# Four-layer network with routed experts on one core: the last layer's expert outputs are combined by indirect adding DMA transfers, and the spectral result stays in SBUF

**Profile.** How to read it: one execution, slowest core, us unless ns; L and a number is a source line. 1 busy time by engine, 2 the same in 40 slices (tenths; PEclk the granted TensorE clock), 3 DMA queues, 4 the chain that set the end, 5 groups by cost and what they waited for, 6 DMA issues and landing times. The chain is left out here.

```text
span 6995.8 us, 71504 instructions
## 1 busy us (share of the span) xinstructions
PE 5760.9 (82%) x24900; PEld 2947.8 (42%) x24900; DVE 3808.3 (54%) x8244; ACT 2692.6 (38%) x3560; POOL 1034.3 (15%) x720
## 2 busy tenths in 40 slices
PE   5886887767788888888869896799789867798998
PEld 3544544224322222222224343465455544455567
DVE  5775776114588888888843232555355557322221
ACT  3443443114376766667653232323223324010100
POOL 2332332004301111011111111000000000212112
PEclk8887888988799999999989998899899989899999
DMA  0000001655633233232311211000000013223245
GB/s 23 13 20 14 13 20 38 216 187 191 165 39 47 35 44 42 34 50 36 39 47 48 73 48 65 6 13 19 13 10 15 13 53 108 81 75 91 78 115 137
DMA packets 369011, 415.28 MB, mean 59 GB/s; under 512 B 25696, under 2 KB 342880, under 8 KB 368480
## 3 DMA queue, kind: packets, MB, share of 16 engines
q1 hardware_dynamic: 360608, 392.58, 22.7%
q0 software_dynamic: 6144, 16.79, 0.8%
q10 hardware_dynamic: 1920, 1.57, 0.1%
HBM read 289.75 MB, written 119.54 MB: 59 GB/s over the span
## 5 line engine op out<-in xcount | busy, mean ns | idle before, releaser
L1331 DVE TENSOR_REDUCE c1b_mx<-c1b_psum 128x1 f32<-128x512 f32 x2048 | 1281.5, 682 | 177.3 <-PE c1b_psum L1204 165.2
L1297 ACT ACTIVATE c1b_pT<-c1b_psum 128x1024 f32<-128x1024 f32 x1024 | 1038.0, 1029 | 508.5 <-PE c1b_psum L1240 479.5
L1204 PE MATMUL c1b_psum<-c1b_ks,c1b_qs 48*128 48x512 bf16 x2048 | 598.5, 405 | 168.5 <-DVE c1b_mx L1331 146.7
L1254 PE MATMUL c1b_psum<-c1b_pT,c1b_v 128*32 128x512 f32 x4096 | 590.0, 646 | 0.0
L1240 PE MATMUL c1b_psum<-c1b_qs,c1b_ks 51*128 51x512 bf16 x2048 | 506.0, 397 | 57.6 <-DMA c1b_qs<-c1b_mT 54.0
L1204 PEld LDWEIGHTS c1b_psum<-c1b_ks,c1b_qs 48*128 48x128 bf16 x2048 | 140.4, 94 | 934.8 <-DVE c1b_mx L1331 745.7
L2486 PE MATMUL d_psum<-d_xT,d_w 128*128 128x512 f32 x1024 | 446.2, 596 | 1.8 <-DVE d_xT L2505 1.8
L622 POOL TENSOR_TENSOR a_gm<-a_gm,a_t 128x512 f32<-128x512 f32 x240 | 323.7, 1349 | 155.2 <-DVE a_t L610 128.5
L610 DVE SCALAR_TENSOR_TENSOR a_t<-a_ex,a_bdt,a_psum 128x128 f32<-128x128 f32 x1024 | 278.7, 342 | 91.0 <-PE a_psum L588 41.8
L2513 ACT ACTIVATE d_gate<-d_psum 128x512 f32<-128x512 f32 x128 | 76.4, 597 | 629.1 <-PE d_psum L2486 629.1
L2486 PEld LDWEIGHTS d_psum<-d_xT,d_w 128*128 128x128 f32 x1024 | 196.0, 192 | 242.8 <-issue 242.1
(11 more groups left out here) (396 smaller groups left out, 9691.5 us busy)
## 6 DMA issues: line engine op xcount, KB each, us to landing
b_w<-in_w SPq DMA_DIRECT2D x64, 1024.0 KB, 10.1
scratch_qk_parts<-c1a_parts SPq DMA_DIRECT2D x64, 384.0 KB, 2.6
c_x<-scratch_x SPq DMA_DIRECT2D x48, 512.0 KB, 3.9
d_w<-in_w SPq DMA_DIRECT2D x48, 512.0 KB, 6.0
c1b_qs<-scratch_qk_parts SPq DMA_DIRECT2D x180, 128.0 KB
c1b_ks<-scratch_qk_parts SPq DMA_DIRECT2D x180, 128.0 KB
c_w<-in_w SPq DMA_DIRECT2D x16, 1024.0 KB, 8.1
scratch_x<-c_x SPq DMA_DIRECT2D x32, 512.0 KB, 2.9
```

The lines of the kernel that those rows point to most:

```text
L1204: last = nc.tensor.matmul(ps[:, bank, :], qs[rows, slot, head, m * P:(m + 1) * P], ks[rows, slot, head, :], start=True, stop=True)
L1254: last = nc.tensor.matmul(ps[32 * i:32 * i + 32, 7, :], v1[:, n % 2, m, head, :], pT[:, (4 * w + i) % RING, :], start=m == 0, stop=m == Q - 1,
L1297: prob_made(nc.scalar.activation(pT[:, t % RING:t % RING + 2, :], ps[:, bank:bank + 2, :], ACT.Exp, scale=HD ** -0.5))
L1331: tile_done(nc.vector.tensor_reduce(mx[:, g % 2, m, head % GH, half:half + 1], ps[:, bank, :], AX.X, ALU.max, negate=True))
```

**Starting point.**

- time, median of 3 runs: 6988.23 us (6979.53 to 6992.18)
- profiled execution: its own time, span: 6997.35 us, 6995.8 us
- busy: PE, DVE, ACT, POOL: 82%, 54%, 38%, 15% of the span
- granted TensorE clock, mean: 0.91
- selection products of `phase_e` (L2587): 1024 matmuls, 226.4 us busy
- gated products of `phase_d` (L2486): 1024 matmuls, 446.2 us busy
- indirect gathers of `phase_d`: 128 issues, 2.8 us median from issue to landing
- memory read, written: 289.75 MB, 119.54 MB

**Task.**

```python
def _L3_ffn_ref(hidden_states, router_w1, router_w2, w1, w2, w3):
    cap = CAPACITY                                   # ceil(512 * 2 / 16) = 64
    router_logits = jax.nn.silu(hidden_states @ router_w1) @ router_w2
    expert_probs = jax.nn.softmax(router_logits.transpose(0, 2, 1), axis=-1)
    expert_weights, token_indices = jax.lax.top_k(expert_probs, cap)
    expert_weights = expert_weights / (expert_weights.sum(-1, keepdims=True) + 1e-09)
    expert_inputs = jax.vmap(lambda h, i: h[i])(hidden_states, token_indices)
    gate = jax.nn.silu(jnp.einsum('becd,edf->becf', expert_inputs, w1))
    value = jnp.einsum('becd,edf->becf', expert_inputs, w2)
    expert_out = jnp.einsum('becf,efd->becd', gate * value, w3)
    weighted = expert_out * expert_weights[..., None]

    def combine(idx, vals):
        return jnp.zeros((s, d), vals.dtype).at[idx.reshape(-1)].add(vals.reshape(-1, d))
    return jax.vmap(combine)(token_indices, weighted)
...
xn = _layernorm(x, axis=-1)
s = _L3_attn_ref(xn, ...)      # spectral filter: projections and a decaying complex recurrence
g = _silu(_L3_ffn_ref(xn, ...))
x = x + s * g
```

**Change tried.** The output rows of an expert are multiplied by their weights as they leave PSUM and added to an accumulator `acc3` in memory by indirect transfers with an adding operation, eight of 128 rows for each expert. The additions of one expert wait until those of the expert before have landed, as two experts may pick the same token; within one expert no row comes twice. The accumulator is filled with zeros from SBUF in `phase_c4`. The spectral result is kept in SBUF (64 KB per partition) and no longer stored and loaded. `phase_e` has no TensorE work left: it loads the accumulator and `x3`, applies SiLU on ScalarE and the product and the sum on VectorE (on GpSimd before), with eight buffer slots and one step of lag. `phase_c4` and `phase_e` run all 16 batches in one unrolled pass without a loop. The gather for the expert after the next is issued behind the additions of the current expert.

```diff
-    with nc.Fori(0, count // per_pass) as g:
+    if count == per_pass:
         with nc.Block() as block:
             for job in jobs:
-                job.block, job.trip, job.b = block, g, g * per_pass + job.j
+                job.block, job.trip, job.b = block, 0, job.j
             pipeline(bodies, jobs, lag, newest_first)
         ph.clear()
+    else:
+        with nc.Fori(0, count // per_pass) as g:
+            with nc.Block() as block:
+                for job in jobs:
+                    job.block, job.trip, job.b = block, g, g * per_pass + job.j
+                pipeline(bodies, jobs, lag, newest_first)
+            ph.clear()
...
-SLOTS_E, LAG_E = 4, 2
+SLOTS_E, LAG_E = 8, 1
...
+            @block.gpsimd
+            def _(pool):
+                link(pool, G, nc.gpsimd.memset(zero[:, :], 0.0))
...
-                at["so"] = A(nc.scalar.copy(so[:, :, :], ps[:, b0:b0 + 2, :]))
+                A(nc.scalar.copy(keep["s3"][:, b, :, :], ps[:, b0:b0 + 2, :].rearrange("p a (q e) -> p (a q) e", q=2)))
...
                 sp.wait_ge(V.sem, at["pr"])
                 stored(sp.dma_start(d["probs3"][b], pr[:, :]), 16)
-                sp.wait_ge(A.sem, at["so"])
-                stored(sp.dma_start(d["s3"][b].rearrange("(q p) e -> p q e", p=P), so[:, :, :]), 16)
+                for q in range(Q):
+                    stored(sp.dma_start(d["acc3"][b, q * P:(q + 1) * P, :], zero[:, :]), 16)
...
-        loop = run_sequences(nc, ph, sequence, count, min(count, 8), LAG_C4, SLOTS_C4, newest_first=True)
+        loop = run_sequences(nc, ph, sequence, count, count, LAG_C4, SLOTS_C4, newest_first=True)
...
+                    for i, t in enumerate((keep["row_f"], keep["row_w"])):
+                        v = ps[part, i, 0:N * P].rearrange("p (b a e) -> p e b a", a=2, e=E3)
                         V(nc.vector.tensor_copy(t[part, :, :], v[:, :, :, h]))
...
+                s3=ph.sb("s3", [P, B, Q, DM]), row_w=ph.sb("row_w", [P, E3, B // 2]),
...
-        ph.pool_dma = x_in
-        V, T, stored = ph.counter("vector_done"), ph.counter("tensor_done"), ph.counter("stored")
+        added = [ph.counter(f"added{j}") for j in range(2)]
+        ph.pool_dma = x_in + added
+        V, T = ph.counter("vector_done"), ph.counter("tensor_done")
+        token_rows = d["acc3"].rearrange("b s e -> (b s) e")
...
                     for j in range(EU):
                         if 1 <= j < EU - 1:
                             weights(j + 1)
-                        for h in range(2):
-                            sp.wait_ge(out_done.sem, j * NP + NP // 2 * (h + 1))
-                            half = slice(NP // 2 * h, NP // 2 * (h + 1))
-                            for a in range(2):
-                                dst = d["eo3"][a::2, g * EU + j, :, :].rearrange("n c e -> c n e")[:, half, :]
-                                stored(sp.dma_start(dst, eo[a * CAP:(a + 1) * CAP, j % 2, half, :]), 16)
-                    sp.wait_ge(stored.sem, 64 * EU)
 
                 @block.vector
                 def _(dve):
                     V(nc.vector.tensor_copy(rix[:, :, :], keep["row_ix"][:, bass.ds(g * EU, EU), :]))
+                    link(dve, V, nc.vector.tensor_copy(rw[:, :, :], keep["row_w"][:, bass.ds(g * EU, EU), :]))
 
                 @block.gpsimd
                 def _(pool):
-                    pool.wait_ge(V.sem, 1)
-                    for j in range(EU):
+                    def gather(j):
                         if j >= 2:
                             pool.wait_ge(turned_made.sem, (j - 1) * NP * KD // 4)
                         for n in range(NP):
                             x_in[j % 2 * NP + n](nc.gpsimd.indirect_dma_start(
                                 xg[:, j % 2, n, :], None, d["xn3"].rearrange("b s e -> (b s) e"),
                                 bass.IndirectOffsetOnAxis(ap=rix[:, j, n:n + 1], axis=0)), 16)
+
+                    pool.wait_ge(V.sem, 2)
+                    gather(0)
+                    gather(1)
+                    for j in range(EU):
+
+                        if j:
+                            pool.wait_ge(added[(j - 1) % 2].sem, 16 * NP * ((j - 1) // 2 + 1))
+                        for n in range(NP):
+                            pool.wait_ge(out_done.sem, j * NP + n + 1)
+                            added[j % 2](nc.gpsimd.indirect_dma_start(
+                                token_rows, bass.IndirectOffsetOnAxis(ap=rix[:, j, n:n + 1], axis=0),
+                                eo[:, j % 2, n, :], None, compute_op=ALU.add), 16)
+                        if j + 2 < EU:
+                            gather(j + 2)
                     for s in x_in:
                         pool.wait_ge(s.sem, 16 * (EU // 2))
+                    for s in added:
+                        pool.wait_ge(s.sem, 16 * NP * (EU // 2))
...
                         for n in range(NP):
                             i = j * NP + n
                             if j >= 2 and n == 0:
-                                dve.wait_ge(stored.sem, 64 * (j - 1))
+                                dve.wait_ge(added[j % 2].sem, 16 * NP * (j // 2))
                             dve.wait_ge(out_made.sem, i + 1)
-                            out_done(nc.vector.tensor_copy(eo[:, j % 2, n, :], ps[:, 6 + i % 2, 0:DM]))
+                            out_done(nc.vector.tensor_scalar(eo[:, j % 2, n, :], ps[:, 6 + i % 2, 0:DM], rw[:, j, n:n + 1], None, ALU.mult))
...
-            b0 = 2 * i
-            job.wait_for_buffers(block.sync, block.vector)
+            job.wait_for_buffers(block.sync)
 
             @block.sync
             def _(sp):
-                for a in range(2):
-                    eo_in(sp.dma_start(eo[a * CAP:(a + 1) * CAP, :, :],
-                                       d["eo3"][b].rearrange("(n a) c e -> a c n e", a=2)[a]), 16)
+                acc_in(sp.dma_start(g[:, :, :], d["acc3"][b].rearrange("(q p) e -> p q e", p=P)), 16)
                 x_in(sp.dma_start(x[:, :, :], d["x3"][b].rearrange("(q p) e -> p q e", p=P)), 16)
-                x_in(sp.dma_start(s3[:, :, :], d["s3"][b].rearrange("(q p) e -> p q e", p=P)), 16)
...
-            @block.tensor
-            def _(pe):
-                pe.wait_ge(eo_in.sem, 32)
-                pe.wait_ge(V.sem, at["sel"])
-                for q in range(Q):
-                    for e in range(EP):
-                        last = nc.tensor.matmul(ps[:, b0 + q // 2, q % 2 * DM:(q % 2 + 1) * DM], sel[:, e, q * P:(q + 1) * P],
-                                                eo[:, e, :], start=e == 0, stop=e == EP - 1)
-                at["ffn"] = T(last)
...
             @block.scalar
             def _(act):
-                act.wait_ge(T.sem, at["ffn"])
-                at["g"] = A(nc.scalar.activation(g[:, :, :], ps[:, b0:b0 + 2, :], ACT.Silu))
...
+                act.wait_ge(acc_in.sem, 16)
+                at["g"] = A(nc.scalar.activation(g[:, :, :], g[:, :, :], ACT.Silu))
+
+            @block.vector
+            def _(dve):
+                dve.wait_ge(A.sem, at["g"])
+                dve.wait_ge(x_in.sem, 16)
+                link(dve, V, nc.vector.tensor_tensor(g[:, :, :], g[:, :, :], keep["s3"][:, b, :, :], ALU.mult))
+                at["out"] = V(nc.vector.tensor_tensor(x[:, :, :], x[:, :, :], g[:, :, :], ALU.add))
 
             @block.sync
             def _(sp):
-                sp.wait_ge(G.sem, at["out"])
+                sp.wait_ge(V.sem, at["out"])
                 stored(sp.dma_start(d["out"][b].rearrange("(q p) e -> p q e", p=P), x[:, :, :]), 16)
...
+            job.done = [(c.sem, c.n) for c in (V, A, stored)]
+
+        loop = run_sequences(nc, ph, sequence, count, count, LAG_E, SLOTS_E, newest_first=True)
```

More of the change, by code:

```diff
@@ L2055, with phase_c4 @@
 SLOTS_C4, LAG_C4 = 4, 3
-SLOTS_E, LAG_E = 4, 2
+SLOTS_E, LAG_E = 8, 1
 ROUND = 1.5 * 2.0 ** 23
-def phase_c4(nc, c, d, count=B):
+def phase_c4(nc, c, d, keep, count=B):
     with ExitStack() as ctx:
@@ L2082, in phase_c4 @@
         load_once(nc, ph, ld)
-        V, A, T = (ph.counter(n) for n in ("vector_done", "scalar_done", "tensor_done"))
+        V, A, T, G = (ph.counter(n) for n in ("vector_done", "scalar_done", "tensor_done", "pool_done"))
         cs, sn = ph.sb("cs", [P, S + 1]), ph.sb("sn", [P, S + 1])
+        zero = ph.sb("zero", [P, DM])
         tt = ph.sb("tt", [P, S])
@@ L2153, in sequence @@
             f = ph.sb(f"f_{i}", [P, 2, S])
-            so = ph.sb(f"so_{i}", [P, Q, DM])
             rT = ph.sb(f"rT_{i}", [RH3, S])
@@ L2285, in _ @@
             def _(sp):
-                sp.wait_ge(stored.sem, 48)
+                sp.wait_ge(stored.sem, 16 * (2 + Q))
             job.done = [(c.sem, c.n) for c in (V, A, T, G, stored)]
-        G = ph.counter("pool_done")
-        loop = run_sequences(nc, ph, sequence, count, min(count, 8), LAG_C4, SLOTS_C4, newest_first=True)
+        loop = run_sequences(nc, ph, sequence, count, count, LAG_C4, SLOTS_C4, newest_first=True)
         next(loop)
@@ L2357, in _ @@
```

(57 more changed lines are left out.)

**Effect.** Run time went down by 2.8%.

The changed kernel takes 6789.36 us (median of 4 runs, 6784.56 to 6792.72) against 6987.32 us before (median of 4, 6979.53 to 6992.18): 198 us less, ratio 0.9717 with a 95% interval of 0.97 to 0.9734. It is faster, and 32 us further than the 6821 us predicted.

A forecast was written before the change was run, and what follows sets the result against it. The prediction took TensorE's selection products to limit the last stage and DMA to bound it afterwards. Savings of 151 + 22 - 6 = 167 us took 6988 to about 6821 us, range 6790 to 6880.

The forecast's parts named there:

- The claim that DMA would bound the last stage: Last stage: DMA takes about 94 us, well above VectorE's 39 us; stage estimated at 122 us, 151 us less.
- the rate of these transfers: Last stage: 25.2 MB for sixteen batches at 267 GB/s, the stage's best stretch before, so about 94 us.
- The spectral stage: Spectral stage: 16 batches in one pass give back about 22 us; zero stores replace as many bytes of spectral stores.
- Additions hidden behind TensorE: Expert stage: only the last additions of each pass are exposed, perhaps 3 us each, 6 us in all.
- The way to a slower kernel: Expert stage: eight additions over 57 us would delay gathers and give all back; little weight, chance of slower 0.05.
- Scaling during the eviction: Expert stage: scaling during the eviction, 424 ns before, hides behind 1.5 us of products.

The follow-up runs named there:

- with halves: Kernel before with one selection product per quarter of a batch instead of eight, experts' outputs still loaded in two transfers over 64 partitions: 6908.35 us (one run).

**Why the prediction had the direction right and the gain too small.**

**Main cause of the measured outcome.** The last stage, from the last expert tile to the end, fell from 273.6 to 96.6 us. That is 177.0 of the 197.5 us that layer 3 lost, and the medians differ by 198.0. Before, TensorE's 1024 selection products held it (226.4 us busy). They are gone, and what is left waits for transfers: ScalarE and VectorE wait for a load at each of 16 batches, while the DMA engines move 332 GB/s at a busy share of 1.03.

**What the parts are worth.** In the kernel before, seven of eight products left out took 95.9 us off this stage. A single pass of 16 batches in place of two of eight took off 22.3 us. In the changed kernel, the spectral result put back through memory added 15.8 us. These sum to 134 of 177 us, though they were measured in different kernels and need not add. The remaining 43 us are by difference only: half the bytes of the experts' results, no loads to 64 partitions, no one-hot tiles, the arithmetic on VectorE and not on GpSimd, and eight buffer slots for four with a shorter lag. Of these only the loads were tried by themselves: whole loads to 128 partitions took off another 14.7 us in the kernel that had one product for eight.

**The claim that DMA would bound the last stage: right.** The forecast said that bytes and not VectorE would set it, and the waits show it. With the spectral result loaded from memory, 8.4 MB more, the last stage of the changed kernel took 112.4 us, 15.8 us longer.

**The term that was mis-sized: the rate of these transfers.** The forecast took 267 GB/s from the fastest stretch of the stage before, so 94 us for 25.2 MB, and added 28 us for start, last batch, drain and imperfect overlap: 122 us. Measured: 96.6 us, 14.1 of them before the first load, where the forecast had 10. The other 82.5 us stood in the forecast at 94 + 18 = 112, 30 too many. The stretch behind the 267 was a mixture: about 200 GB/s under loads to 64 partitions, 350 to 380 under those to 128, with the engines shown full in both. The changed stage has only the second kind and moved 332 GB/s over 60 us. At that rate its bytes take 76 us, which is 18 of the 30 us; the other 12 are allowances for the last batch, the drain and the overlap that ran beside the transfers. Two runs tie the low rate to the partitions: in the kernel before with one product for eight, the experts' rows loaded to 128 partitions at once raised 275 to 334 GB/s, and in the changed kernel the accumulator loaded in two halves of 64 partitions brought dips to about 200 GB/s back and cost 7.6 us. That last number is under half of the 18 us by which 8.4 MB at 200 and at 350 GB/s differ. About 6 us of the difference are slack that the changed kernel had, by an estimate (it moved 332 GB/s where up to 366 were reached); the rest stays open.

**The spectral stage: right.** Forecast 22 us from removing the pass change (VectorE's busy time in the two stretches that it was read from differs by 21.1 us), measured 23.8. The kernel before with a single pass shows the same stage at 228.6 us, against 228.2 in the changed kernel. That the spectral store became stores of zeros had no part in it that can be seen.

**Additions hidden behind TensorE: right, but their ends cost twice the forecast.** 6 us were forecast for the last additions of two passes. Measured against the kernel before, TensorE stands 7.3 us longer at the pass change and the first load of the last stage comes 6.1 us later, 13.4 in all. The expert stage as a whole is 4.9 us longer; the 6.1 us lie inside the 96.6 us of the last stage. Each addition holds GpSimd for 1557 ns, not the gather's 946, with 300 ns between two. So one starts every 1.86 us, while the evictions of the last expert come 1.72 us apart, and GpSimd falls behind at each end. Plain indirect stores in their place took 5.0 and 4.2 us off the two ends, and made the expert and the last stage together 9.1 us shorter.

**The way to a slower kernel.** The prediction gave a small chance to additions that delay the gathers, which would have needed eight additions to last over 57 us. They land in 3.9 us each (median), start 1.86 us apart, and TensorE was busy 98.84 of 100 us with them.

**Scaling during the eviction: right.** It lengthened the eviction from 424 to 484 ns, which hides in the 1.72 us from one eviction to the next.

**Range.** The measured 6789.36 us lie 0.6 us under the lower end of 6790. With the transfers at the measured 332 GB/s and the other terms as forecast the sum would have given 6803 us, inside the range; the forecast missed by both, the rate and the allowances that overlapped.

**What to carry to other kernels.**

When a stage will become bound by transfers, read the rate of the transfers that will remain, slice by slice, and not the mean of a stretch that also holds others; a DMA busy share at its limit doesn't say that the rate is at its limit. A scatter by adding transfers can replace one-hot products where TensorE has no idle time to spend on them; what it costs appears where a pass ends and the last additions must land before anything else may start. Before ascribing a difference of some 10 us to a change in a kernel of 7 ms, compare stage by stage, for the unchanged stages alone differed by up to 22 us between executions.

**What the runs showed of the hardware.**

With the DMA engines shown as full, most slices of the kernel before moved 189 to 219 GB/s under loads to 64 partitions and 322 to 388 GB/s under loads to 128; the changed kernel with the accumulator loaded in halves dipped to 179 to 240 GB/s in the same way.

VectorE's operations took longer where GpSimd computed at the same time. The one-hot operation (128x512, one tile read from SBUF) takes 539 ns in the kernel before, at most 547, where in the timeline VectorE's turn begins when GpSimd's second operation has ended. With seven of eight selection products left out both work at once. From the timeline of that kernel with whole loads to 128 partitions (start us, duration us):

```profile
6740.26 2.41 POOL L2601 TENSOR_TENSOR e_x<-e_x,e_g 128x1024 f32<-128x1024 f32 x1
6740.39 2.31 DVE L2566 COPY e_ix<-keep_slot_ix 128x8 f32 x1
6742.62 0.16 DVE L2567 COPY e_w<-keep_slot_w 128x8 f32 x1
```

A copy of 8 elements per partition, 0.16 us for its like a line below, lasts 2.31 us and ends at 6742.70, when GpSimd's operation ends (6742.67). The Trainium skill, "SBUF — State Buffer", section "SBUF: two separate sides", describes the port pair shared by VectorE and GpSimd as an exclusive lock: of a GpSimd operation and a VectorE operation in a mode with two ports, the one that starts first holds the pair for its whole instruction and the other blocks. By that rule, these rows agree, GpSimd having started first; which mode the copy ran in, no trace shows. Such stops are the likely reason for the means of 824 and 952 ns of the one-hot tiles in those two kernels, with halves and with whole loads; no run took GpSimd's work away from them, so the cause is not shown.
